# Eight-core attention and mixture of experts: projections, attention and selection in one order of work, one slot list per expert

### What is the reference?

```python
xn = layernorm(x)                                   # x: 4 x 2048 x 2048 f32
q, k, v = (l2norm(heads(xn @ w.T)) for w in (wq, wk, wv))   # 16 heads of 128
scores = where(causal, (q @ k.T) * tau, -inf)
attn = (softmax(scores) @ v) * nu
w = softmax(xn @ gate_w.T)                          # 32 experts
full_w = keep_top8(w); full_w /= full_w.sum()
y = sum_e full_w[:, e] * ((silu(xn @ w_gate[e]) * (xn @ w_up[e])) @ w_down[e])   # inner size 768
out = x + attn + y
```

### What was edited?

- Tokens are owned in alternate blocks of 128. With own blocks first, the causal blocks are r and 8+r for each own query block from r on, and the only masks left are on 128 x 128 diagonals.
- Eight groups of two heads. Their k and v projections are one matmul group of 512 columns, q one of 256. Weights are laid out on the host so that a group's k and v come in two loads, q in one.
- Score pieces have at most 512 query columns. In the product with v, the exponentials are the stationary operand and v has a 129th column of ones, so sums and output come out by token. Attention goes out as a ninth y row for each token.
- The pieces of group g-1 stand between the projection units of group g. Router, selection and tables stand between the units of groups 0 and 1.
- Transposes before the projections run in bf16; the square roots go to GpSimd; the k scale is in the exponential's scale.
- One slot list per expert with eight tiles of 128. G takes even and odd slots as its two halves; T, for tiles 2 to 7, and D, for tiles 1 to 7, take their column counts from registers.
- Eight row and eight y buffers. The next expert's gathers are issued between the gate and up loads, in G; T's output is f32 in PSUM and takes two units of a tile.

```diff
-NGRP = 4
-TILES = (0, 4, 1, 5, 2, 6, 3, 7)
+YR = NTOP + 1
+NG = 8
+def head_pieces():
+    out = []
+    for r in range(4):
+        for kt in (r, 8 + r):
+            out.append((kt, 128 * r, 512, True, 0))
+    for r in range(8):
+        for kt in (r, 8 + r):
+            out.append((kt, max(512, 128 * r), 1024, r >= 4, 1))
+    return out
+def first_schedule():
...
+    for g in range(1, NG):
+        units = [("KV", g, i) for i in range(16)] + [("Q", g, i) for i in range(8)]
+        at = [("AT", g - 1, p) for p in range(NP + 2)]
+        u0 = 13 if g == 1 else 0
+        for n, u in enumerate(units):
+            out.append(u)
+            for _ in range(3):
+                if sel:
+                    out.append(sel.pop(0))
+            if n >= u0:
+                upto = (NP + 2) * (n - u0 + 1) // (24 - u0)
+                out += at[done:upto]
...
+        units += tr[0] + tr[1]
+        units += dn[0][:1] + tr[2] + dn[3] + dn[0][1:] + tr[3]
+        units += dn[1][:1] + tr[4] + dn[4] + dn[1][1:] + tr[5]
+        units += dn[5] + dn[2][:1] + tr[6] + dn[6] + tr[7] + dn[2][1:] + dn[7]
+D_ORDER = (3, 0, 4, 1, 5, 6, 2, 7)
...
-    xn_oth = AT("xn_oth", [128, NIC * TOK], BF16, offset=124 * KB)
+    xnT = AT("xnT", [128, NIC, 2 * TOK], BF16, offset=o)
...
+                if more:
+                    for m in range(NICC):
                         e.wait_ge(S["unit_mm"], UNIT_NO[("G", ee, m, 1)] + 1)
-                        load_ring(e, RG * (ee + 1) + m)
-                        if m < 2:
-                            gather_rows(e, 8 * (ee + 1) + m, bound_g)
-                for i in range(8):
-                    if ee + 1 < NEXP and i < 6:
-                        gather_rows(e, 8 * (ee + 1) + i + 2, bound_g)
-                    scatter_y(e, 8 * ee + i, bound_s)
+                        load_ring(e, ee + 1, m)
+                        for r in ((), (0,), (1, 2), (3, 4), (5, 6), (7,))[m]:
+                            e.wait_ge(S["unit_mm"], UNIT_NO[("T", ee, r, 1)] + 1)
+                            gather_rows(e, ee + 1, r, bound_g)
+                for r in D_ORDER:
+                    scatter_y(e, ee, r, bound_s)
+                if more:
+                    e.wait_ge(S["unit_mm"], UNIT_NO[("D", ee, D_ORDER[-1], 1)] + 1)
                     for m in range(NICC, RG):
-                        load_ring(e, RG * (ee + 1) + m)
+                        load_ring(e, ee + 1, m)
...
+        def pe_av(e, g, p):
...
+            for j in range(c0 // 128, c1 // 128):
+                jj = j % 4
+                dst = P[6][:, jj * 129:(jj + 1) * 129] if jj < 3 else P[7][:, 0:129]
+                last = e.matmul(dst, lhsT=pT[a % 6][:, j * 128 - c0:(j + 1) * 128 - c0], rhs=v_sb[g % 2][:, kt, h, :],
+                                start=(first and jj in (0, 3)), stop=(kt == 8 + j), skip_group_check=True)
...
+        def pe_rows_tr(e, ee, r, half, shape_t):
...
+            for k in range(8):
+                ic = 8 * half + k
+                dst, rx = PQ[n % NSLOT][:, k * 128:(k + 1) * 128], ident_bf[:]
+                if shape_t is not None:
+                    dst, rx = dst.shape_from_register(shape_t), rx.shape_from_register(shape_t)
+                last = e.matmul(dst, lhsT=rows[r][:, ic * 128:(ic + 1) * 128], rhs=rx, start=True, stop=True)
...
+                e.tensor_scalar(vv[:, :, 0], cnt2[:], 1.0, 512.0, ALU.max, ALU.min)
+                e.tensor_scalar(vv[:, :, 1:8], gef[:], 511.0, 1.0, ALU.mult, ALU.add)
+                e.tensor_scalar(vv[:, :, 8:14], gef[:, :, 1:7], 127.0, 1.0, ALU.mult, ALU.add).then_inc(S["vt_v"], 1)
```

More of the change, by code:

```diff
@@ L21 @@
 NICC = CI // 128
-NGRP = 4
+NTOP = 8
+YR = NTOP + 1
+NG = 8
 EPS_LN = 1e-5
 EPS_L2 = 1e-8
-NEG_BIG = -1e30
 KB = 1024
[L30 to L39, removed]
@@ new lines, in head_pieces, with masks_before @@
+def head_pieces():
[7 more added lines that the diff above has]
+    return out
+PIECES = head_pieces()
+NP_HEAD = len(PIECES)
+NP = 2 * NP_HEAD
+DIAG_NO = [0]
+for _p in PIECES:
+    DIAG_NO.append(DIAG_NO[-1] + _p[3])
+def masks_before(a):
+    return (a // NP_HEAD) * DIAG_NO[-1] + DIAG_NO[a % NP_HEAD]
@@ L138, in build_nc @@
     rec4 = [A(f"rec4_{i}", [128, 4], F32) for i in range(4)]
[L139 to L144, removed]
+    rk = [A(f"rk{i}", [128, 16, 2], F32) for i in range(2)]
+    rec_o = A("rec_o", [128, 4], F32)
+    top8 = A("top8", [128, 8, 8], F32)
+    negmax = A("negmax", [128, 8], F32)
     need = A("need", [128, 8], F32)
@@ L177, in build_nc @@
[L177 to L192, removed]
@@ new lines, in build_nc @@
+    rows = [AT(f"rows{i}", [128, C], BF16, offset=o + (72 + 4 * i) * KB) for i in range(NT)]
+    xg = AT("xg", [128, NIC, 2, 512], BF16, offset=o + 104 * KB)
+    h_sb = AT("h_sb", [128, NICC, NT, 128], BF16, offset=o + 136 * KB)
+    ga_sb = [AT(f"ga_sb{i}", [128, 512], BF16, offset=o + (148 + i) * KB) for i in range(2)]
+    y_sb = [AT(f"y_sb{i}", [128, C], BF16, offset=o + (150 + 4 * i) * KB) for i in range(NT)]
+    yk_sb = [AT(f"yk_sb{i}", [128, YR, C], BF16, offset=o + 36 * KB * i) for i in range(2)]
@@ L246, in sync_program @@
+            e.wait_ge(S["at_st0"], 16 * (NG // 2))
+            e.wait_ge(S["at_st1"], 16 * (NG // 2))
+            for i in range(NT):
+                e.wait_ge(S[f"y_st{i}"], 16 * NEXP)
+            yk_src = y_d.rearrange("(t k) c -> t k c", k=YR)
             for tc in range(8):
@@ new lines, in pe_ln_tile, with pe_proj @@
+        def pe_ln_tile(e, i):
+            e.wait_ge(S["ln_out"], i + 1)
+            if i >= 2:
+                e.wait_ge(S["xev_a"], i - 1)
+                e.wait_ge(S["xev_v"], i - 1)
+            dst = LT[i % 2][:].bitcast(BF16)
+            for ic in range(NIC):
+                last = e.transpose(dst[:, ic * 128:(ic + 1) * 128], xbf[i % 2][:, ic * 128:(ic + 1) * 128], ident_bf[:])
+            last.then_inc(S["x_tr"], 1)
+        def pe_proj(e, kind, g, i):
+            u = unit_no(g, kind, i)
+            if kind == "KV":
+                if i == 0:
+                    e.wait_ge(S[f"wa_in{g % 2}"], 16 * (g // 2 + 1))
+                if g == 0:
+                    e.wait_ge(S["xev_a"], i + 1)
+                    e.wait_ge(S["xev_v"], i + 1)
+            elif i == 0:
+                e.wait_ge(S["wq_in"], 16 * (g + 1))
+            if u >= 2:
+                e.wait_ge(S["pj_sq"], u - 1)
+                e.wait_ge(S["pj_out"], u - 1)
+            n = 512 if kind == "KV" else 256
+            for ic in range(NIC):
+                if kind == "KV" and i == 0 and ic == 8:
+                    e.wait_ge(S[f"wb_in{g % 2}"], 16 * (g // 2 + 1))
+                rhs = wkv[g % 2][:, ic, :] if kind == "KV" else wq[:, ic, :]
+                last = e.matmul(P[u % 2][:, 0:n], lhsT=xnT[:, ic, i * 128:(i + 1) * 128], rhs=rhs,
@@ L448, in pe_slots @@
+            last.then_inc(S["rt_mm"], 1)
         def pe_slots(e):
@@ L461, in pe_slots @@
[L461 to L477 removed]
+                dst = P[3][:, 256 + t * NEXP:256 + (t + 1) * NEXP]
@@ new lines, in pe_slots @@
+                for tp in range(t):
+                    e.matmul(dst, lhsT=ones_bf[:], rhs=sel_bf[:, tp * NEXP:(tp + 1) * NEXP], start=(tp == 0), stop=False)
+                e.matmul(dst, lhsT=us_sb, rhs=sel_bf[:, t * NEXP:(t + 1) * NEXP], start=(t == 0), stop=True)
+            for t in range(8):
+                last = e.matmul(P[3][0:1, 0:NEXP], lhsT=onescol[:], rhs=sel_bf[:, t * NEXP:(t + 1) * NEXP],
+                                start=(t == 0), stop=(t == 7))
+            last.then_inc(S["pos_mm"], 1)
@@ new lines, in pe_table @@
+        def pe_table(e, n):
+            t, g = n // 4, n % 4
+            if n == 0:
+                e.wait_ge(S["fld_v"], 1)
+            e.wait_ge(S["oh_v"], n + 1)
+            for k in range(8):
+                ex = 8 * g + k
+                last = e.matmul(tab_bank(ex), lhsT=oh_w[n % 4][:, k, :],
+                                rhs=fld_w[:, t * NEXP + ex].rearrange("p j f -> p (j f)"),
+                                start=(t == 0 and ex % 12 == 0), stop=(t == 7), skip_group_check=True)
+            last.then_inc(S["oh_mm"], 1)
@@ L525, in pe_down, with pe_shapes @@
                         rw, dst = rw.shape_from_register(shape_w), dst.shape_from_register(shape_w)
-                    last = e.matmul(dst, lhsT=h_sb[:, ic * TOK + r * 128:ic * TOK + (r + 1) * 128], rhs=rw,
+                    last = e.matmul(dst, lhsT=h_sb[:, ic, r, :], rhs=rw,
                                     start=(ic == 0), stop=(ic == NICC - 1))
             last.then_inc(S["unit_mm"], 1)
+        def pe_shapes(e, vals, one, ee):
+            e.load(vals, vt_sb[0:1, ee * 16:ee * 16 + 14])
+            sh = [e.shape_register((ee % 2) * 16 + i) for i in range(14)]
+            for q in range(0, 14, 4):
+                e.move_shape(sh[q:q + 4], [((one, v), (one, one), (one, one), (one, one)) for v in vals[q:q + 4]])
+            return sh
         def pe_experts(e):
```

(99 more changed lines are left out.)

1252 lines of the change are left out of this document (515 added, 737 removed).

### Where does the old version spend its time?

The page is one execution under the profiler, slowest core; times in us unless marked ns, Lnnn a source line. Parts: engine busy times, 40 slices in busy tenths (PEclk is TensorE's granted clock), DMA queues, the critical chain, the costliest instruction groups (busy, mean ns, idle before and its releaser), DMA issues.

```text
span 4433.6 us, 68651 instructions; the slowest of 8 cores (4315.8 to 4433.6 us)
## 1 busy us (share of the span) xinstructions
PE 2991.9 (67%) x27744; PEld 1957.2 (44%) x27808; DVE 1469.5 (33%) x2608; ACT 1321.8 (30%) x2738; POOL 801.3 (18%) x1014
## 2 busy tenths in 40 slices
PE   3558798797897256665666566667677667676755
PEld 2223143242341145544554455456456455564532
DVE  2324344444444723222322232233232233232321
ACT  3323334334334023222322232232232233232310
POOL 1011001010000012222222232222222232222210
PEclk7679798898897567777788777778778778787877
DMA  5232012021010365887677758757757758677568
GB/s 116 71 67 39 0 20 39 1 39 20 1 20 1 59 114 105 139 148 130 110 137 140 142 105 150 152 117 137 168 116 153 161 116 171 133 139 171 115 184 309
DMA packets 163516, 470.97 MB, mean 106 GB/s; under 512 B 66436, under 2 KB 91396, under 8 KB 133508
## 3 DMA queue, kind: packets, MB, share of 16 engines
q0 software_dynamic: 156432, 398.85, 48.0%
q1 hardware_dynamic: 6772, 67.73, 4.4%
HBM read 848.13 MB, written 146.80 MB: 224 GB/s over the span
## 4 chain that ended last, share of the span: by engine, by line
PE 40%; DMA 40%; DVE 8%; ACT 6%; issue 3%; POOL 1%; ACTq 1%; DVEq 0%; another core or an unknown queue 0%; SPq 0%; POOLq 0%
DMA rows<-xn_rows,idg_sb 35%; PE PQ L359 13%; PE PQ L507 7%; PE PQ L490 5%; PE PQ L526 5%; DVE rec L810 2%; DMA yk_sb<-y_rows 2%; PE PQ L408 2%; PE PQ L405 2%; DMA y_rows<-y_sb,ids_sb 2%; PE PQ L424 2%; ACT y_sb L722 2%; DVE oh_w L924 1%; ACT xg L704 1%; PE PQ L563 1%
## 5 line engine op out<-in xcount | busy, mean ns | idle before, releaser
L490 PE MATMUL PQ<-ident_bf,rows 128*128 128x128 bf16 x4096 | 391.5, 272 | 731.6 <-DMA rows<-xn_rows,idg_sb 647.5
L507 PE MATMUL PQ<-xg,ring 128*128 128x0 bf16 x12288 | 764.9, 230 | 57.6 <-ACT xg L704 42.7
L507 PEld LDWEIGHTS PQ<-xg,ring 128*128 128x128 bf16 x12288 | 759.4, 104 | 59.6 <-ACT xg L704 56.2
L526 PE MATMUL PQ<-ring,h_sb 128*128 128x0 bf16 (+1 forms) x6144 | 704.4, 255 | 115.1 <-DMA ring<-wd 39.2
L490 PEld LDWEIGHTS PQ<-ident_bf,rows 128*128 128x128 bf16 x4096 | 340.2, 125 | 776.4 <-issue 696.3
L722 ACT ACTIVATE y_sb<-PQ,wsl_sb 128x1024 bf16<-128x1024 f32 x256 | 285.2, 1114 | 1199.4 <-DMA y_rows<-y_sb,ids_sb 714.7
L526 PEld LDWEIGHTS PQ<-ring,h_sb 128*128 128x128 bf16 x6144 | 369.4, 104 | 414.0 <-issue 194.2
L953 DVE COPY xg<-PQ 128x1024 bf16<-128x1024 bf16 x256 | 177.1, 692 | 1087.4 <-PE PQ L490 1018.3
L959 DVE TENSOR_TENSOR h_sb<-ga_sb,PQ 128x512 bf16<-128x512 bf16 x384 | 264.2, 688 | 544.9 <-ACT ga_sb L713 538.0
L969 DVE TENSOR_SCALAR y_sb<-PQ,wsl_sb 128x1024 bf16<-128x1024 f32 x256 | 328.7, 1284 | 302.6 <-PE PQ L526 236.2
L280 POOL DMA_INDIRECT rows<-xn_rows,idg_sb x256 | 263.0, 1027 | 910.3 <-PE PQ L490 854.9
(11 more groups left out here) (176 smaller groups left out, 2211.3 us busy)
## 6 DMA issues: line engine op xcount, KB each, us to landing
ring<-guw POOLq DMA_DIRECT2D x192, 1024.0 KB, 31.4
ring<-wd POOLq DMA_DIRECT2D x96, 1024.0 KB, 18.0
yk_sb<-y_rows SPq DMA_DIRECT2D x8, 4096.0 KB, 23.8
x_sb<-x SPq DMA_DIRECT2D x24, 1024.0 KB, 5.1
wt_sb<-wkt POOLq DMA_DIRECT2D x64, 128.0 KB, 8.5
wt_sb<-wvt POOLq DMA_DIRECT2D x64, 128.0 KB, 8.6
wt_sb<-wqt POOLq DMA_DIRECT2D x64, 128.0 KB, 9.0
out<-out_sb SPq DMA_DIRECT2D x8, 1024.0 KB, 7.5
```

What stands on the lines that cost most here:

```text
L490: last = e.transpose(pair[:, ic * 128:(ic + 1) * 128], rows[g % 2][:, ic * 128:(ic + 1) * 128], ident_bf[:])
L507: last = e.matmul(pair[:, b * 512:(b + 1) * 512].shape_from_register(shape_n), lhsT=ring[ic][:, icc * 256 + b * 128:icc * 256 + (b + 1) * ...
L526: last = e.matmul(dst, lhsT=h_sb[:, ic * TOK + r * 128:ic * TOK + (r + 1) * 128], rhs=rw, start=(ic == 0), stop=(ic == NICC - 1))
```

### What were the times without the change?

| | before |
|---|---|
| median of 3 runs | 4482.31 us (4481.48 to 4526.88) |
| profiled execution | 4435.52 us, span 4433.6 us |
| mean granted clock, cores | 0.790 to 0.805 |
| busy of the span | PE 67%, DVE 33%, ACT 30%, POOL 18% |
| queue q0 (GpSimd's), share of 16 engines | 48.0% |
| first stage with selection, by the slices | about 0 to 1500 us |
| experts | about 1500 to 4200 us |
| combine | about 4200 to 4434 us |
| ring<-guw, issue to landing, median | 31.4 us |
| ring<-wd, issue to landing, median | 18.0 us |
| yk_sb<-y_rows, 4096 KB, issue to landing | 23.8 us |
| chain that ended last | PE 40%, DMA 40% (rows<-xn_rows 35%), DVE 8%, ACT 6% |

### What happened to the run time?

Faster: a run takes 16.5% less time than it did.

Ten runs of the changed kernel have a median of 3726.67 us (3706.04 to 3884.0); those of the kernel before on the same chips 4504.59 us (4421.11 to 4637.18). The ratio of the two is 0.8346, 95% interval 0.8293 to 0.8398.

What follows compares the result with a forecast made beforehand. Bounds: expert gathers queued behind weight loads, and a first stage of TensorE with gaps. Sum as written: 4482 - 480 (experts) - 515 (first stage) + 20 (ninth y row) = 3467 us; predicted 3465 us, range 3260 to 3720.

Steps and rivals of the forecast that it cites:

- What bounded the experts before: Experts: two gathers of about 25 us per expert wait behind 1 MB weight loads; an expert takes 83 us.
- Eight row buffers take one of two waits away: Experts: with eight row buffers instead of two, one of the two gather waits of about 25 us per expert goes.
- What is left is the queue: Experts: 58 us transfers plus 7 us without load issue, 65 us; taken as 68 for denser asking; saves 480 us.
- Cheaper transposes and down products by one slot list: Experts: tile transposes and down products cost less with one list; no separate size given.
- First stage, 985 instead of 1500 us, -515: First stage: 825 us of work, some 130 for start, last attention and scaling chain, some 30 for clock; saves 515 us.
- the 70 us read as selection alone: End of the first stage in the kernel before: 70 us of selection with nothing beside it.
- 825 were summed: First stage, TensorE: projections 614 us; scores, product with v, and transposes with router and tables about 70 us each.
- its clock, which was forecast to fall: First stage: a lower clock under denser work, 0.86 before, adds some 30 us.
- The idle time: First stage: start, the last group's attention and the scaling chain after short q projections add some 130 us.
- Interleaving: First stage: only the last group's attention is charged in the 130 us added to the work; hiding has no separate size.
- Ninth y row in the combine, +20 us: Combine: the ninth y row costs about 20 us.
- The rival, loads stretched by eight cores asking at once: Experts stay at 83 us, q chains and selection hold first stage at 1500; 4500 us in all; no separate chance.

### Why was the prediction right in direction and too low?

The main cause of the measured outcome: the kernel takes 17% less time (ratio 0.8346) for two reasons.

Three fifths, 427 of 702 us in the mean of the cores, come from a shorter first stage, until the first transposes of gathered rows. TensorE is busy for 267 us less in it and idle for 154 us less. Matmuls with ones for the softmax sums (145 us) and for spreading the reciprocals (64 us) are gone and the transposes run in bf16 (38 us less), all upper bounds, as groups overlap in time; a granted clock of 0.90 instead of 0.82 gives some of the 267 us too. This part is read from the profiles; no run undid it.

Two fifths, 280 us, come from the experts, which take 74.0 us each instead of 83.0, and there from the buffers, as runs show. With two row and two y buffers in place of eight each, and all else as changed, an expert took 96.0 us and the kernel as long as before the change (ratio 1.0001, interval 0.9887 to 1.0114). So the buffers take 22 us off an expert, and the rest of the change, with gathers and scatters in the order of that run, makes it 13 us longer. With two row buffers alone 14 to 15 us an expert are lost (4181 us in all), with two y buffers alone 10 us (4033 to 4093 us).

Point by point:

- **What bounded the experts before.** Gathers standing in GpSimd's queue behind weight loads of 1 MB. Right, as far as the changed kernel shows it; the kernel before was not run with its gathers moved. In the changed kernel, with nothing moved but the next expert's gathers, ahead of the gate and up loads, TensorE's wait for rows fell from 565 to 34 us and the kernel took 3390 to 3439 us, ratio 0.7656. The Trainium skill, page "DMA: Bandwidth & Descriptors", section "SWDGE vs HWDGE vs iDMA", says that DMAs issued from GpSimd have a single queue context; this trace agrees: the loads, gathers and scatters that GpSimd issues stand under one queue, q0, with 395 MB.
- **Eight row buffers take one of two waits away.** Half right. The chain of waits holds one gather in place of two, but TensorE's total wait for rows fell only from 648 us, 28 of them ahead of the first expert, to 565 us. In place of two waits, of which the gate and up products covered most of one, there is one that they cover less of, since the first gather now stands behind five loads, not four. TensorE's wait for rows in the kernel before (us in total, times, longest):

```profile
PE PQ L490 <- DMA rows<-xn_rows,idg_sb: 647.5, 89, 28.3
```

- **"What is left is the queue": 58 us of transfers and 7 us in which no load can be issued, taken as 68 us an expert. This is the step that failed most; 74.0 us were measured.** The transfers came to 60 us (DMA share 0.81 of 74.6 us), close to the forecast. The term that was mis-sized is the time in which the DMA engines have nothing to do: 14 us an expert, not 7 (10 with the 3 us added for denser asking). In the trace the first gather comes 12 us and the second 19 us after the gate and up products end, 30 us of transposes and down products begin only then, and in their last 14 us the DMA engines are at 0.25, because the next down weights are issued only behind them. With all gathers issued ahead of the gate and up loads an expert took 64.1 us at a DMA share of 1.01, so the queue is a real bound, but the changed kernel does not reach it. The miss against 68 us is 6 us x 31 = 186 us; the saving in the experts was forecast as 480 us and was 280.
- **Cheaper transposes and down products by one slot list.** Named as a gain; not borne out for the transposes. Run with full 128 columns again they took 88 us more of TensorE, and the kernel took 3670 to 3678 us, against 3706 to 3732 us of the changed kernel. The down products and the single list were not undone alone.
- **The y buffers.** The prediction gave them no price. They are worth 10 us an expert. With two of them TensorE waited 296 instead of 33 us for ScalarE's copy into a y buffer, which waits for the scatter that frees it, and the scatter waits in the same queue as a gather.
- **First stage, 985 instead of 1500 us, -515.** The forecast saving was 88 us too high. Counted to the first transposes of gathered rows the stage went from 1588 to 1162 us, 427 us less. The 1500 us, and the 70 us read as selection alone, ended too early: attention ran until about 1462 us, the tables until about 1566, and the first rows came at 1589. TensorE's work came to 847 us where 825 were summed. That is in part luck, since its clock, which was forecast to fall, rose from 0.82 to 0.90, and several terms were larger than summed: the groups of scores and of the product with v are busy for 129 and 132 us, not 70 each, if partly at the same time as others. The idle time was mis-sized: 321 us instead of 130. Of it 54 us pass before the first transposes, 51 us in front of the table products, and 123 us at VectorE's masks and its copies of attention.
- **Interleaving.** The prediction took attention and selection to be hidden between the projections without loss. Put back into blocks of their own, they let the experts begin 19 us (attention) and 17 us (selection) earlier. So the first stage is not shorter because of this order.
- **Ninth y row in the combine, +20 us.** +5 us were measured; the load of nine y rows lands in 26.5 us instead of 23.8.
- **The sum.** It was added wrongly: 4482 - 480 - 515 + 20 is 3507, not 3467, and the number given, 3465 us, rests on that. The range from 3260 to 3720 us ends just below the median of 3726.67 us, and the executions compared, 3706 to 3732 us, lie about its end.
- **The rival, loads stretched by eight cores asking at once.** At most small: an expert's transfers kept the DMA engines for 60 us in the changed kernel and for 64 us when they were never idle. No run with fewer cores shows whether the other cores are the reason.

### What carries over to other kernels?

In a queue that serves small gathers, scatters and large loads in order, price a transfer by what stands in front of it, and issue what the next stage needs first ahead of the loads. More buffers allow this and do not bring it about: TensorE's wait for rows went from 648 to 565 us with the change and its eight row buffers, and to 34 us once the gathers were issued first. A lower bound by the queue's busy time holds only if the engine work that gates the next issue lies under it: draw one period with its gaps before taking the bound. Taking columns out of matmuls that run in a stretch paced by other engines gained nothing here.

### What was not expected of the hardware?

- A drain on GpSimd stood for 35.6 us, until 50.3 us, although the instruction before it took 0.57 us. The last of the five weight loads that GpSimd had issued before it landed at 49.9 us. With the drain left out and the product moved to VectorE, the product came 0.69 us after its input.
- With more columns in the transposes the granted clock of the expert stage rose from 0.81 to 0.85 (core 3, 1170 to 3400 us), and down products of the same shape went from 250 to 241 ns in the mean. Four executions with the short transposes have 0.80 to 0.82 there, so the rise is hardly chance; that the short transposes lower the clock is the likely reading, and no run tests it otherwise.
- Two row and two y buffers, which the kernel before had too at 83.0 us an expert, give 96.0 us in the new order of gathers and units. TensorE waits 900 us for rows instead of 648, and 228 us for ScalarE's copies into y buffers instead of 51; which part of the new order does this was not tried.
